# Attention scores in rounds of two banks, with the units of three engines written out

**Trace summary.** One profiled execution on the slowest core, in us unless ns is written; L12 is line 12 of the kernel. 1 busy time (PEld: TensorE's weight loads), 2 busy tenths in 40 slices (PEclk: granted clock), 3 DMA queues, 4 the chain that ended last, 5 costly groups with the idle time before them and its releaser, 6 DMA issues.

```text
span 1368.6 us, 24933 instructions
## 1 busy us (share of the span) xinstructions
PE 1320.5 (96%) x7554; PEld 827.6 (60%) x7554; DVE 753.4 (55%) x1444; ACT 753.8 (55%) x1021; POOL 190.9 (14%) x364
## 2 busy tenths in 40 slices
PE   6999999999999999998699999999999999999996
PEld 4665333333333333333488888888888888888885
DVE  6995373646556453325753854737547375473733
ACT  4677999999999999996221222212222122221311
POOL 4665031212122221301000000000000000000000
PEclk9998999999999999999799999999999999999998
DMA  5689644544444433321110100100001000010000
GB/s 181 238 248 267 183 128 117 133 136 117 124 132 115 134 82 93 89 54 47 39 31 0 37 11 0 46 0 31 15 0 46 0 31 15 0 46 0 16 0 18
DMA packets 65881, 102.75 MB, mean 75 GB/s; under 512 B 13088, under 2 KB 27296, under 8 KB 64416
## 3 DMA queue, kind: packets, MB, share of 16 engines
q1 hardware_dynamic: 64752, 100.75, 25.6%
q10 hardware_dynamic: 1072, 1.31, 0.3%
HBM read 68.45 MB, written 33.55 MB: 75 GB/s over the span
## 4 chain that ended last, share of the span: by engine, by line
PE 50%; DVE 0%; issue 0%; DVEq 0%; ACT 0%
PE psum L1412 48%; PE psum L1121 2%; PE psum L1131 0%; DVE y L1588 0%; DVE st L1156 0%; DVE y L1168 0%; DVE ob L1519 0%; DVEq L1326 0%; DVE mv_ffn L1159 0%; ACT sd L1461 0%; DVE rs L1166 0%; DVE mv_ffn L1161 0%; DVEq L88 0%; DVEq L1327 0%; DVEq L1531 0%
## 5 line engine op out<-in xcount | busy, mean ns | idle before, releaser
L965 ACT ACTIVATE probs<-psum 128x1024 f32<-128x1024 f32 (+1 forms) x576 | 505.8, 1028 | 7.7 <-PE psum L993 5.5
L1012 PE MATMUL psum<-probs,V 128*32 128x512 f32 (+3 forms) x2560 | 326.3, 541 | 0.0
L993 PEld LDWEIGHTS psum<-QT,KT 64*128 64x128 f32 x1280 | 112.8, 185 | 239.5 <-ACT probs L965 224.1
L1486 ACT ACTIVATE temp<-psum,S_scales 128x512 f32<-128x512 f32 x128 | 86.7, 689 | 293.4 <-PE psum L1412 292.9
L1412 PE MATMUL psum<-ha_s,Wr 128*128 128x512 f32 x1024 | 240.7, 396 | 0.0
L1412 PE MATMUL psum<-hb_s,Wr 128*128 128x512 f32 x1024 | 240.2, 395 | 0.0
L993 PE MATMUL psum<-QT,KT 64*128 64x512 f32 (+3 forms) x1280 | 228.3, 423 | 3.4 <-ACT probs L965 1.9
L1412 PEld LDWEIGHTS psum<-ha_s,Wr 128*128 128x128 f32 x1024 | 192.9, 188 | 45.0
L1412 PEld LDWEIGHTS psum<-hb_s,Wr 128*128 128x128 f32 x1024 | 192.1, 188 | 45.0
L940 POOL TENSOR_SCALAR_AFFINE_SELECT probs<-probs 128x256 f32<-128x256 f32 (+1 forms) x288 | 111.9, 408 | 401.7 <-ACT probs L965 394.6
L1056 DVE COPY o_sb<-psum 128x512 f32<-128x512 f32 x32 | 22.0, 688 | 243.6 <-PE psum L1012 243.6
(11 more groups left out here) (86 smaller groups left out, 901.7 us busy)
## 6 DMA issues: line engine op xcount, KB each, us to landing
KT<-qk_parts SPq DMA_DIRECT2D x256, 64.0 KB, 2.3
QT<-qk_parts SPq DMA_DIRECT2D x256, 64.0 KB, 2.3
staged<-wffn SPq DMA_DIRECT2D x11, 1024.0 KB, 5.2
v_all<-vst SPq DMA_DIRECT2D x8, 1024.0 KB, 5.9
qk_parts<-hi SPq DMA_DIRECT2D x16, 512.0 KB, 5.4
qk_parts<-lo SPq DMA_DIRECT2D x16, 512.0 KB, 7.0
V<-v_all SPq DMA_DIRECT2D x32, 256.0 KB, 3.2
X<-x SPq DMA_DIRECT2D x8, 512.0 KB, 7.6
```

Of the source, the lines that this page charges most:

```text
L965: nc.scalar.activation(probs[i % NPB][:, 0:n], p_s[i % NSB][:, 0:n], ACT.Exp).then_inc(probs_ready, 1)
L993: ins = pe.matmul(p_s[i % NSB][:, n * QW + c:n * QW + c + w], KT[rows, h // 2, kb * P:(kb + 1) * P], QT[rows, h // 2, qt * QW + q0:qt * QW ...
L1012: ins = pe.matmul(p_o[order % 2][h * STRIP:(h + 1) * STRIP, q0:q0 + w], V[:, kb, h, :], probs[i % NPB][:, n * QW + c:n * QW + c + w], star ...
L1486: nc.scalar.activation(dst, bank[n % NBK][:], ACT.Gelu, scale=S[:, layer, m:m + 1]).then_inc(h23_ready, 1)
```

**Starting point.**

| | us |
|---|---|
| median of 3 runs | 1371.43 (1370.66 to 1372.6) |
| profiled execution, its own time | 1370.28 |
| its span | 1368.6 |
| TensorE matmuls busy | 1320.5 |
| ScalarE busy | 753.8 |
| VectorE busy | 753.4 |
| GpSimd busy | 190.9 |

**Computes.**

```python
# x: (2, 2048, 256); 16 heads of 16; layernorm over the last axis
def attn(x, Wq, Wk, Wv, Wo, q_norm_w, k_norm_w):
    q, k, v = heads(x @ Wq), heads(x @ Wk), heads(x @ Wv)
    q = apply_rope(rmsnorm(q, q_norm_w), cos, sin)
    k = apply_rope(rmsnorm(k, k_norm_w), cos, sin)
    attn = jnp.einsum('bhqd,bhkd->bhqk', q, k) * scale
    attn = attn + jnp.triu(jnp.full((T, T), -jnp.inf), k=1)
    out = jnp.einsum('bhqk,bhkd->bhqd', jax.nn.softmax(attn, axis=-1), v)
    return out.transpose(0, 2, 1, 3).reshape(B, T, d) @ Wo

def ffn(x):   # tlin(x, w, s) = einsum('bsi,oi->bso', x, w) * s
    h = silu(tlin(x, w1_w, w1_s)) * tlin(x, w2_w, w2_s)
    h = gelu(tlin(h, h1_w, h1_s))
    h = gelu(tlin(h, h2_w, h2_s))
    return tlin(h, w3_w, w3_s)

x = x + layernorm(attn(layernorm(x)))
x = x + layernorm(ffn(layernorm(x)))
```

**Change tried.** The banks of a query tile are cut into rounds of two from its first on, so that a unit has 68 rounds. As 68 is no multiple of nine or of three, the buffer of a round is now taken from its number counted over all units, and for that the loops over units of GpSimd, ScalarE and TensorE are written out, eight copies each. The synchronization keeps its form, with constants as values.

```diff
--- before.py
+++ after.py
@@ -71,6 +71,11 @@
         return t
 
 
+def turn_of(u, i, buffers):
+
+    return (u * NGR + i) % buffers
+
+
 def at(it, per, n):
 
     return it * per + n
@@ -145,12 +150,9 @@
 
     groups = []
     for qt, banks in score_banks():
-        cuts = [1] + [2] * ((len(banks) - 2) // 2) + [1]
-        assert sum(cuts) == len(banks)
-        at_ = 0
-        for i, c in enumerate(cuts):
-            groups.append((qt, banks[at_:at_ + c], i == len(cuts) - 1))
-            at_ += c
+        assert len(banks) % 2 == 0
+        for i in range(0, len(banks), 2):
+            groups.append((qt, banks[i:i + 2], i == len(banks) - 2))
     return groups
 
 
@@ -168,7 +170,7 @@
 NPB = 9
 NSB = 3
 LAG = 4
-assert NGR % NPB == 0 and NGR % NSB == 0
+assert NGR % 2 == 0
 HAS_TRI = [any(tri for _, tri in banks) for _, banks, _ in GROUPS]
 NMASK = sum(HAS_TRI)
 
@@ -945,10 +947,10 @@
 
         def put_mask(u, i):
             wait_apart(pool, passed, probs_ready, at(u, NGR, i + 1 + NSB))
-            mask(probs[i % NPB], [tuple(tri) for _, tri in GROUPS[i][1]]).then_inc(masked, 1)
+            mask(probs[turn_of(u, i, NPB)], [tuple(tri) for _, tri in GROUPS[i][1]]).then_inc(masked, 1)
 
         MASKS = [i for i in range(NGR) if HAS_TRI[i]]
-        with pool.Fori(0, NU) as u:
+        for u in range(NU):
             for i in MASKS:
                 put_mask(u, i)
         pool.memset(g.ones[:], 1.0).then_inc(ones_ready, 1)
@@ -962,12 +964,12 @@
                 n = len(banks) * QW
                 act.wait_ge(scores_ready, at(u, NGR, i + 1))
                 act.wait_ge(probs_used, at(u, NGR, i + 1))
-                nc.scalar.activation(probs[i % NPB][:, 0:n], p_s[i % NSB][:, 0:n],
+                nc.scalar.activation(probs[turn_of(u, i, NPB)][:, 0:n], p_s[turn_of(u, i, NSB)][:, 0:n],
                                      ACT.Exp).then_inc(probs_ready, 1)
                 if first and i in (1, 3):
                     prepared.put_hi(act, prepared.n - 2 + i // 2)
         body(0, True)
-        with act.Fori(1, NU) as u:
+        for u in range(1, NU):
             body(u, False)
 
         act.wait_ge(scores_ready, NU * NGR)
@@ -990,7 +992,7 @@
             pe.wait_ge(probs_ready, at(u, NGR, i + 1))
             for n, (kb, h, q0, w, c) in in_turn(banks):
                 rows = slice((h % 2) * PARTS, (h % 2 + 1) * PARTS)
-                ins = pe.matmul(p_s[i % NSB][:, n * QW + c:n * QW + c + w],
+                ins = pe.matmul(p_s[turn_of(u, i, NSB)][:, n * QW + c:n * QW + c + w],
                                 KT[rows, h // 2, kb * P:(kb + 1) * P],
                                 QT[rows, h // 2, qt * QW + q0:qt * QW + q0 + w],
                                 start=True, stop=True)
@@ -1010,7 +1012,7 @@
             for n, (items, _) in enumerate(banks):
                 for kb, h, q0, w, c in items:
                     ins = pe.matmul(p_o[order % 2][h * STRIP:(h + 1) * STRIP, q0:q0 + w],
-                                    V[:, kb, h, :], probs[i % NPB][:, n * QW + c:n * QW + c + w],
+                                    V[:, kb, h, :], probs[turn_of(u, i, NPB)][:, n * QW + c:n * QW + c + w],
                                     start=(kb == KPQ * qt), stop=(kb == (0 if qt else 3)),
                                     skip_group_check=True)
             ins.then_inc(probs_used, 1)
@@ -1041,7 +1043,8 @@
         pe.wait_ge(prepared.sq_ready, prepared.n)
         scores(0, 2)
         assert NSB == 3
-        peeled(pe, NU, body)
+        for u in range(NU):
+            body(u, u == 0, u == NU - 1)
         for i in range(LAG):
             values(NU - 1, NGR - LAG + i)
         pe.wait_ge(probs_ready, NU * NGR + NSB)
```

**After the run.** Run time went down by 1.0%.

| | before, us | after, us |
|---|---|---|
| median | 1371.1 (1370.66 to 1372.6, 4 runs) | 1357.4 (1356.76 to 1358.75, 4 runs) |
| span of the profiled execution | 1368.6 | 1355.0 |
| ScalarE busy | 753.8 | 747.5 |
| exponentials | 576 | 544 |

The ratio is 0.9898 (95% interval 0.9886 to 0.991): 13.7 us faster, where 8.6 were forecast and 11.9 were the range's far end.

The account below looks back on a forecast made before the run. The prediction took ScalarE's exponentials in the attention stage as the bound. Its terms, 7.6 + 1.7 - 0.7 = 8.6 us saved, gave 1362.8 us, 8 times in 10 between 1359.5 and 1367.0 us.

Parts of the forecast that it names:

- Step 1: Attention stage: ScalarE's exponentials set the pace; between 200 and 580 us TensorE waits 205.2 us for ScalarE, ScalarE 3.2 us for TensorE.
- Step 2: ScalarE's exponentials: eight one-bank rounds (4.65 us) become four two-bank ones (3.70 us), saving 0.95 us a unit, 7.6 us in all.
- Step 3: ScalarE's loop turn: most of the 0.35 us gaps go, 1.7 us saved; longer rounds at the attention stage's ends cost 0.7 us.
- Step 4: Feed-forward stage just starts earlier; eight code copies bring no halt, though 2 us at each of seven units would cost 14 us.

**Why the prediction was wrong on the size.**

The prediction said: faster by 8.6 us, to 1362.8 us, with 1359.5 as the low end of its range. The kernel took 1357.4 us, 13.7 us less than before. The direction was right, in part by luck, since the sum had the wrong terms. Two steps failed. What TensorE's delays cost ScalarE was put at one gap for each turn of the loop, 1.7 us, and measured 10.4 us; what the exponentials saved was put at 7.6 us and measured 2.1 us.

**The main cause.** Before, ScalarE was stalled by TensorE for 1.30 us in each of the eight units, 10.4 us in all, and after it is not. With half of TensorE's off-diagonal products of probabilities and values left out, and rounds and exponentials untouched, the kernel before came down from 1371.31 to 1357.88 us and its unit from 63.89 to 62.59 us; the changed kernel with the same products left out took 1356.61 us. So nearly the whole difference is TensorE's time. TensorE makes the values of two rounds in one block, and the block takes 0.98 us with two banks, 0.99 us with three and 0.99 us with four, since the four heads run side by side. A one-bank round shortens ScalarE's pair of rounds from 1.83 to 1.41 us, but not TensorE's 0.99 us for the values. Before, a unit had 36 pairs of rounds, eight of them with three banks; after, it has 34, and all are full. The one-bank first round also shifted the pairing on the diagonal: in three of the four query tiles the values at its end took 1.65 us and, with scores, held TensorE for 2.31 us, where it is 1.42 or 1.43 and some 2.08 us after; in the smallest tile they took 1.41 us already.

By the trace, the values of a unit add up to 38.3 us before and 35.8 us after. With each block of scores at the shortest time seen for its number of loads (0.43 us for two loads to 0.72 us for eight; 0.66 us for the usual four), TensorE, never waiting, would need about 61.5 us for a unit before and 58.5 us after (an estimate from these durations), against ScalarE's 62.6 and 62.3 us. So TensorE had about 1.1 us of reserve in a unit before, and ScalarE still stalled for 1.3 us at the places where TensorE had fallen behind; after, it has about 3.8 us and no stall is left.

The Trainium skill, "TensorEngine Tiling (Array Packing)", Key Properties, says that different tiles of the array can load weights and multiply in parallel. The 0.98, 0.99 and 0.99 us for two, three and four heads' values agree.

**Step 1, ScalarE sets the pace, since TensorE waits for it far longer (205.2 us against 3.2 us).** Half right, and the half that was wrong is the term of 10.4 us. ScalarE was the tighter engine, but the 205.2 us were no reserve of TensorE. They are idle time of the weight loads, and much of it is time in which TensorE was still multiplying the values of the block before: a wait of 0.84 us put down to ScalarE stands also ahead of scores in pairs of rounds that took TensorE 1.65 us, about as short as three banks of values with four of scores ever were. A block-by-block sum would have shown how little was free.

**Step 2, the price of an exponential, 0.95 us a unit.** Wrong by a factor of almost four. The prediction divided busy time by count and found 0.58 us for one bank and 0.93 us for two, so 0.23 us fixed for each instruction. But the exponentials overlap, and the busy time of a group counts the overlaps with its neighbours. From end to end they take 0.490 and 0.917 us, so two one-bank exponentials cost only 2 x 0.490 - 0.917 = 0.06 us more than one of two banks. Four fewer in a unit save 62.59 - 62.33 = 0.26 us, 2.1 us in all, where 7.6 were forecast.

The Trainium skill, "Perfetto Trace Analysis", Optimizing Scalar/DVE Operations, gives ScalarE about 51 ns of access overhead for each instruction on PSUM, and says that the profiled latency is about twice that, since the write-acknowledgement half overlaps with the next instruction. The 0.06 us is near its 51 ns. The overlap is there too, but larger than 51 ns: a two-bank exponential had a mean duration of 1073 ns before and 1314 ns after, against 917 ns from end to end.

**Step 3, the gap at the turn of the loop, 1.7 us in the sum, less 0.7 us for a longer first and last round of the stage.** Wrong cause. With the loops written out but the rounds left as they were, the kernel took 1370.2 us against 1371.17 (ratio 0.9995, 0.9986 to 1.0005). The gap of 0.35 us did not stand at the turn of the loop but ahead of round 67 of 0 to 71: it was one of the stalls behind TensorE, near the start of the smallest query tile. The others did not show as gaps: three stalls of some 0.23 us in a unit left ScalarE idle for only 0.12 us each, and the timeline had merged the exponentials across them. Of the 0.7 us little was to be seen: the first exponential, now of two banks, ended at 124.13 us in place of 123.83, but behind the last one nothing became longer (730.3 us against 731.1).

**Step 4, the feed-forward stage only starts earlier; eight copies of the code bring no halt.** Right, as far as the trace shows: from the second unit on there is no gap, and six units took 62.33 to 62.44 us each. The support that was given for it was misread, though. The first unit before does show gaps above 0.36 us, of 0.72, 0.69 and 0.37 us between 132 and 138 us, ahead of the stretch that was read; all three ended with TensorE's scores.

The terms put together: 2.1 us from fewer exponentials and 10.4 us from stalls make 12.5 of the 12.7 us by which the attention stage became shorter; the first unit, which still overlaps the stage ahead, gained 1.8 us, a little more than the others. About 1 us of the 13.7 lies outside that stage and is no larger than the scatter of single runs.

**What was tried and fell.** That two one-bank rounds in a row let ScalarE run dry was the first explanation of the stalls, since they stood right behind such rounds. With the same one-bank rounds set apart the stalls moved and the kernel stayed at 1370.21 us. Putting the late scores ahead of a part of the values made it slower, 1402.88 us, because the values cut apart cost 0.98 us for each half.

**How the 10.4 us divide.** With the one-bank rounds kept but put behind the diagonal, the time was 1365.29 us, and 0.72 of the 1.30 us in a unit went. No block of values at the end of the diagonal took 1.65 us any more, and the one at the end of the smallest tile fell from 1.41 to 0.57 us. With these durations the values of a unit add up to about 36.9 us (an estimate), against 38.3 before and 35.8 with the change. 0.58 us of stall stayed, with 36 pairs as before. That they belong to the pairs that are not full was not tried by itself, nor why the shifted pair at the end of the diagonal takes 1.65 us for its values and not 1.42.

**What to carry to other kernels.**

Where two engines hand work to each other in rounds, add up what a round costs each of them when nothing holds it back, before calling one the bound; an idle weight-load queue and a long list of waits are no measure of reserve. A round that is smaller for one engine can be as long as ever for the other, so even sizes can be worth more than the price of the instructions saved. And the price of one more instruction on an overlapping engine is the distance between ends, not busy time divided by count.

**What the runs showed of the hardware that was not expected.**

Products into 32 columns of TensorE for two, three and four different heads took 0.98, 0.99 and 0.99 us as a block, at a granted clock of 1.00. An exponential over 512 columns of PSUM cost 0.490 us and one over 1024 columns 0.917 us from end to end, so splitting one costs only 0.06 us, and eight copies of a unit's code on three engines ran without a gap from the second unit on.
